# The second attention stage of an eight-stage network, recast into units of eight heads

### What does this kernel compute?

```python
x = concatenate([q, k, v], axis=-1)
ig = (x @ Wi + bi).transpose(0, 2, 1)[..., None]
fg = (x @ Wf + bf).transpose(0, 2, 1)[..., None]
log_f = log_sigmoid(fg)
F = cumsum(log_f, axis=2)                               # along the tokens, per head
log_D = where(tril, F_s - F_t, -inf) + ig_t
max_log_D = max(log_D, axis=-1, keepdims=True)
D = exp(log_D - max_log_D)
C = (qh @ kh.T) / sqrt(16) * D
normalizer = maximum(abs(C.sum(-1)), exp(-max_log_D))
h = (C / (normalizer + 1e-6)) @ vh
hn = (h - mean(h)) * rsqrt(var(h) + 1e-6) * ln_scale    # per head of 16 columns
x = x + hn
```

### What does the change do?

The gates move to 128 rows (32 for each batch: input and forget gates, 16 heads each), with 256 tokens along a row; the two context parts of the gate weights are added first and their product is issued ahead of the layer norm's transposes. A unit is now eight heads of one batch (8 units instead of 64). The scores come from 32-row products with keys masked by parity (as in the first attention stage, `l0`), the key term is the bias of ScalarE's exponential, which reads the spread maximum out of PSUM, the causal mask is a select on GpSimd, and VectorE multiplies pieces of 1024. Normalising and the layer norm of the heads go by batch, partly inside the loop and partly on GpSimd. In the diff, removed lines of the stage are left out.

```diff
...
 def l4_views(k):
-    return {"gates": area(k.small_w, 0, 6, 32), "scale": area(k.small_w, 192, D), "bi": k.small_w[0:A_NH, 448:449],
-            "bf": k.small_w[0:A_NH, 449:450]}
+    return {"gates": area(k.small_w, 680, 6, 48), "scale": area(k.small_w, 192, D), "bi": k.small_w[:, 448:449],
+            "bf": k.small_w[:, 449:450]}
...
+    v1 = area(k.SC, 0, NT, A_NH, 32)
+    kpar = [area(k.SC, 4096 + 2048 * i, KC, TOK) for i in range(2)]
+    ig, fg, nab, F, a, negM, em, ones = (area(k.SC, 8192 + S * i, S) for i in range(8))
+    aT, emT = area(k.SC, 10240, 2, P), area(k.SC, 10496, 2, P)
+    ring = [area(k.WA, 2048 + 1024 * i, 1024) for i in range(8)] + [area(k.SC, 10752, 1024)]
+    sums = [area(k.WA, 1024 * i, 4, S) for i in range(2)]
+    sq = area(k.SC, 11776, 2, D)
...
+    hmu, hvar, hstd = (k.sb(f"l4_{n}", [P, NT * A_NH]) for n in ("hmu", "hvar", "hstd"))
+    UN = 2 * B
+
+    def piece(u, i):
+
+        return ring[(3 * u + i) % 9]
...
@@ -1650,208 +1654,303 @@
         @block.gpsimd
         def _(pool):
             chain = k.pool_chain
...
+            wait_weights(pool, k, "l4")
+            nc.gpsimd.tensor_tensor(wsum[:], v["gates"][:, 2:4, :], v["gates"][:, 4:6, :], ALU.add).then_inc(wsum_ready, 1)
+            for par in range(2):
+                nc.gpsimd.tensor_scalar(kpar[par], k.ctxT[:], k.parity[:, par:par + 1], float(A_HD) ** -0.5, ALU.mult, ALU.mult
+                                        ).then_inc(keys_ready, 1)
+            chain.done(nc.gpsimd.memset(v1[:, :, :, A_HD:32], 0.0))
+            nc.gpsimd.memset(v1[:, :, :, A_HD:A_HD + 1], 1.0).then_inc(ones_ready, 1)
+
+            def causal(u):
+                for i in range(3):
+                    pool.wait_ge(exp_done, 4 * u + (2, 4, 4)[i])
+                    n, width = (8, P) if i == 2 else (4, S)
+                    block_ = piece(u, i).rearrange("p (h n) -> p h n", n=width)[:, :, 0:P]
+                    nc.gpsimd.affine_select(out=block_, in_=block_, compare_op=ALU.is_ge, fill=0.0, base=0,
+                                            pattern=[[0, n], [1, P]], channel_multiplier=-1).then_inc(sel_done, 1)
+
+            def squared(b):
+                h = heads[:, 2 * b:2 * b + 2, :]
+                pool.wait_ge(mean_ready, b + 1)
+                chain.done(nc.gpsimd.tensor_tensor(by_head(h), by_head(h), hmu[:, groups(b)].unsqueeze(2).to_broadcast([P, 2 * A_NH, A_HD]),
+                                                   ALU.subtract))
+                if b:
+                    pool.wait_ge(var_ready, b)
+                nc.gpsimd.tensor_tensor(sq, h, h, ALU.mult).then_inc(sq_ready, 1)
+
+            def scaled(b):
+                h = heads[:, 2 * b:2 * b + 2, :]
+                pool.wait_ge(sq_ready, b + 1)
+                nc.gpsimd.tensor_tensor(h, h, v["scale"].unsqueeze(1).to_broadcast([P, 2, D]), ALU.mult).then_inc(scaled_ready, 1)
+
+            causal(0)
+            for i in range(UN):
+                if i + 1 < UN:
+                    causal(i + 1)
+                if i in (5, 7):
+                    squared((i - 5) // 2)
+                    scaled((i - 5) // 2)
+            squared(2)
+            scaled(2)
+            scaled(3)
+            pool.wait_ge(grown, 1)
+            nc.gpsimd.tensor_tensor(k.x[:, 0:6, :], k.x[:, 0:6, :], heads[:, 0:6, :], ALU.add).then_inc(added, 1)
...
         @block.tensor
         def _(pe):
             wait_weights(pe, k, "l4")
+            pe.wait_ge(wsum_ready, 1)
+
+            def gates(i, wt, src, first):
+
+                for c in range(KC):
+                    for b in range(B):
+                        last = nc.tensor.matmul(bank[2 + i][32 * b:32 * (b + 1), 0:S], wt[:, c, 16 - 16 * i:48 - 16 * i],
+                                                src[:, c, b * S:(b + 1) * S], start=(first and c == 0),
+                                                stop=(not first and c == KC - 1))
+                        if not first and c == KC - 1:
+                            last.then_inc(g_full, 1)
+
+            for i in range(2):
+                gates(i, wsum, k.ctxT, True)
             ln_pe(k, s)
             for i in range(2):
...
+                gates(i, v["gates"], k.xnT, False)
+
...
             for i, r in enumerate((a, em)):
...
+                pe.wait_ge(rows_ready, i + 1)
+                for c in range(2):
+                    last = nc.tensor.transpose(bank[6 + i][:, c * P:(c + 1) * P], r[:, c * P:(c + 1) * P], k.ident[:])
+                last.then_inc(gT_full, 1)
+                if i == 0:
+                    pe.wait_ge(negm_ready, 1)
+
+            def maxima(n):
+
+                u, j = divmod(n, 4)
+                b, c = divmod(u, 2)
+                wait_slot(pe, exp_done, n, 2)
+                for e in range(2):
+                    row = 32 * b
+                    h = 8 * c + 2 * j + e
+                    last = nc.tensor.matmul(bank[4 + n % 2][:, e * S:(e + 1) * S],
+                                            k.ident[row:row + A_NH, row + h:row + h + 1].to_broadcast([A_NH, P]),
+                                            negM[row:row + A_NH, :], start=True, stop=True)
+                last.then_inc(mb_full, 1)
+
+            def products(u, i):
+
+                b, c = divmod(u, 2)
+                t0 = P if i == 2 else 0
+                if u or i == 2:
+                    pe.wait_ge(prod_done, 3 * u + (2 if i == 2 else 0))
+                for par in range(2):
+                    for r in (range(4) if i == 2 else (2 * i, 2 * i + 1)):
+                        last = nc.tensor.matmul(bank[r][:, par * (S - t0):(par + 1) * (S - t0)],
+                                                kpar[par][32 * r:32 * (r + 1), c, b * S + t0:b * S + t0 + P],
+                                                k.xnT[32 * r:32 * (r + 1), c, b * S + t0:(b + 1) * S], start=True, stop=True)
+                        if par == 1:
+                            last.then_inc(qk_full, 1)
 
             def values(u):
...
+                b, c = divmod(u, 2)
+                pe.wait_ge(prod_done, 3 * (u + 1))
+                if u:
+                    pe.wait_ge(sums_ready, u)
+                for half in range(2):
+                    for tc in range(2):
+                        for w in range(4):
+                            h = 4 * half + w
+                            rhs = piece(u, 2)[:, h * P:(h + 1) * P] if tc else piece(u, half)[:, w * S:(w + 1) * S]
+                            last = nc.tensor.matmul(bank[6][32 * w:32 * (w + 1), half * S + tc * P:(half + 1) * S],
+                                                    v1[:, 2 * b + tc, 8 * c + h, :], rhs, start=(tc == 0), stop=(tc == 1))
+                            if half == 1 and tc == 1:
+                                last.then_inc(pv_done, 1)
+
+            def turn_sums(t, at):
+                b, i = divmod(t, 2)
+                pe.wait_ge(sums_ready, 2 * (b + 1))
+                for q in range(4):
+                    last = nc.tensor.transpose(bank[at][:, q * P:(q + 1) * P], sums[b % 2][:, q, i * P:(i + 1) * P], k.ident[:])
                 last.then_inc(turned_full, 1)
+
+            for n in range(4):
+                maxima(n)
+            pe.wait_ge(keys_ready, 2)
+            pe.wait_ge(v1_ready, 1)
+            pe.wait_ge(emT_ready, 1)
+            for i in range(UN):
+                for j in range(3):
+                    if i + 1 < UN:
+                        maxima(4 * (i + 1) + j)
+                    products(i, j)
+                if i + 1 < UN:
+                    maxima(4 * (i + 1) + 3)
+                if i:
+                    values(i - 1)
+                if i >= 3:
+                    if i > 3:
+                        pe.wait_ge(heads_ready, i - 3)
+                    turn_sums(i - 3, 7)
+            values(UN - 1)
+            turn_sums(5, 0)
+            turn_sums(6, 1)
+            turn_sums(7, 2)
 
         @block.vector
         def _(dve):
             chain = k.dve_chain
             wait_weights(dve, k, "l4")
+            nc.vector.memset(ones, 1.0)
             ln_dve(k, s, have_stats=True)
...
+
+            dve.wait_ge(f_ready, 1)
+            nc.vector.scalar_tensor_tensor(nab, fg, -1.0, fg, ALU.mult, ALU.min).then_inc(nab_ready, 1)
+            dve.wait_ge(g_full, 8)
+            nc.vector.tensor_scalar(ig, bank[3][:, 0:S], v["bi"], None, ALU.add)
+            dve.wait_ge(ln_ready, 1)
+            chain.done(nc.vector.scalar_tensor_tensor(fg, fg, 0.0, nab, ALU.min, ALU.subtract))
+            chain.done(nc.vector.tensor_tensor_scan(F, ones, fg, 0.0, ALU.mult, ALU.add))
+            nc.vector.tensor_tensor(a, ig, F, ALU.subtract).then_inc(rows_ready, 1)
+            dve.wait_ge(rows_ready, 1)
+            chain.done(nc.vector.tensor_tensor_scan(nab, a, a, -3e38, ALU.max, ALU.max))
+            nc.vector.tensor_scalar(negM, nab, -1.0, None, ALU.mult).then_inc(negm_ready, 1)
+            nc.vector.tensor_tensor(em, nab, F, ALU.add).then_inc(rows_ready, 1)
```

(201 more changed lines are left out.)

37 lines of the change are left out of this document (8 added, 29 removed).

### What does the profiler show before the change?

How to read it: one execution, slowest core, us unless ns; L and a number is a source line. 1 busy time by engine, 2 the same in 40 slices (tenths; PEclk the granted TensorE clock), 3 DMA queues, 4 the chain that set the end, 5 groups by cost and what they waited for, 6 DMA issues and landing times. The chain is left out here.

```text
span 1871.9 us, 24163 instructions
## 1 busy us (share of the span) xinstructions
PE 1653.7 (88%) x8667; PEld 1251.3 (67%) x8667; DVE 1223.6 (65%) x2558; ACT 932.3 (50%) x1564; POOL 590.8 (32%) x431
## 2 busy tenths in 40 slices
PE   7879889999879899999985999299995699999998
PEld 3546456666644677777761766188884599999997
DVE  5854677677631888888874556845546866666666
ACT  4622345455433888888872222222211455665664
POOL 1000000000010444444442310144540276666664
PEclk9969999999989898898997999599997699999999
DMA  3030100000010000000005000000003021111000
GB/s 129 2 152 0 53 0 1 1 0 1 1 68 1 1 1 1 1 1 1 1 3 211 1 1 1 0 1 1 1 1 115 23 57 46 46 51 46 7 1 23
DMA packets 16327, 49.22 MB, mean 26 GB/s; under 512 B 3656, under 2 KB 4560, under 8 KB 14288
## 3 DMA queue, kind: packets, MB, share of 16 engines
q1 hardware_dynamic: 15056, 47.15, 7.1%
q10 hardware_dynamic: 1152, 0.53, 0.1%
HBM read 46.62 MB, written 1.05 MB: 25 GB/s over the span
## 5 line engine op out<-in xcount | busy, mean ns | idle before, releaser
L2321 DVE SCALAR_TENSOR_TENSOR x_sb<-bank,SC_late_sb,x_sb 128x256 f32<-128x256 f32 x512 | 206.3, 476 | 128.8 <-PE bank L2252 128.8
L2357 POOL TENSOR_TENSOR l_a_lo_sb<-SC_late_sb,l_a_hi_sb 128x512 fp32r<-128x512 f32 x136 | 177.3, 1306 | 64.2 <-ACT SC_late_sb L2342 64.2
L1495 POOL MEMSET ctx_sb<- 90x2048 f32 x1 | 1.8, 1801 | 516.0 <-POOLq L900 516.0
L2252 PE MATMUL bank<-l_w_hi_sb,l_a_hi_sb 128*128 128x256 f32 x544 | 153.7, 282 | 1.1 <-DVE x_sb L2316 1.1
L2252 PE MATMUL bank<-l_w_hi_sb,l_a_lo_sb 128*128 128x256 f32 x544 | 153.9, 283 | 0.0
L2252 PE MATMUL bank<-l_w_lo_sb,l_a_hi_sb 128*128 128x256 f32 x544 | 153.9, 283 | 0.0
L2337 ACT ACTIVATE SC_late_sb<-bank 128x512 f32<-128x512 f32 x136 | 80.2, 590 | 143.2 <-PE bank L2238 143.2
L1509 POOL TENSOR_TENSOR WB_sb<-l_keyexp_sb 128x1035 f32<-128x1035 f32 x32 | 61.6, 1943 | 244.5 <-DVE WB_sb L1450 95.8
L2348 POOL TENSOR_TENSOR l_w_lo_sb<-WA_late_sb,l_w_hi_sb 128x512 fp32r<-128x512 f32 x68 | 88.4, 1302 | 116.8 <-DVE l_w_hi_sb L2274 116.8
L1561 ACT ACTIVATE WA_sb<-bank,l_negm_sb 128x1024 f32<-128x1024 f32 (+1 forms) x96 | 102.5, 1103 | 25.3 <-PE bank L1331 25.2
L2238 PE MATMUL bank<-l_xT_hi_sb,l_w_hi_sb 128*128 128x512 f32 x272 | 107.5, 395 | 0.0
(11 more groups left out here) (406 smaller groups left out, 4413.0 us busy)
## 6 DMA issues: line engine op xcount, KB each, us to landing
WA_late_sb<-experts SPq DMA_DIRECT2D x68, 256.0 KB, 2.7
WB_sb<-l_gu SPq DMA_DIRECT2D x1, 5632.0 KB, 19.6
WB_sb<-l_dn SPq DMA_DIRECT2D x1, 3072.0 KB, 26.4
ctx_sb<-ctx SPq DMA_DIRECT2D x2, 1024.0 KB, 6.6
WB_sb<-l_w SPq DMA_DIRECT2D x2, 1024.0 KB
WA_sb<-l_wq SPq DMA_DIRECT2D x1, 2048.0 KB, 11.6
WA_sb<-l_wo SPq DMA_DIRECT2D x1, 2048.0 KB, 18.2
WB_sb<-l_up_e SPq DMA_DIRECT2D x1, 2048.0 KB, 9.2
```

The source lines that it names most:

```text
L2252: last = nc.tensor.matmul(bank[4 + u % 4][:, m * D:(m + 1) * D], aT[a][:, i % R_AHEAD, t * P:(t + 1) * P], wt[b][:, i % R_SPLIT, D:2 * D], ...
L2321: last = nc.vector.scalar_tensor_tensor(k.x[:, t, :], src[:, m * D:(m + 1) * D], route[:, t, i - R_SHC:i - R_SHC + 1], k.x[:, t, :], ALU.m ...
L2357: nc.gpsimd.tensor_tensor(aT[1][:, i % R_AHEAD, ts], sq[:, g % 4, :], aT[0][:, i % R_AHEAD, ts].bitcast(F32), ALU.subtract).then_inc(a_lo_ ...
```

### How long did it take before?

| what | before |
|---|---|
| median of 3 runs | 1873.86 us (1873.82 to 1874.03) |
| profiled execution, its own time | 1874.04 us |
| profiled execution, span | 1871.9 us |
| busy in the span: PE, DVE, ACT, POOL | 1653.7, 1223.6, 932.3, 590.8 us |
| 1140 to 1150 us, inside the 64 units: PE, DVE, ACT, POOL busy | 10.00, 5.79, 3.10, 0.00 us of 10 |
| granted clock there | 1.00 |
| 1180 to 1200 us, the end of the stage: PE, DVE busy | 0.37, 18.68 us of 20 |
| L1786, VectorE multiply 128x384 out of PSUM | 547 ns |
| L1849, ScalarE exponential 128x384 | 523 ns |
| L1655, GpSimd affine select 128x2048 | 2.01 us |
| L1833, last gate row ready on ScalarE | starts at 1014.43 us |

### What was expected?

The prediction took TensorE to bound the stage's units, with start and end also on the path. Savings of 57 us (units), 30 us (start) and 11 us (end) sum to 98 us, giving about 1775 us, range 1756 to 1794 us.

### Did it help?

The kernel now needs 4.3% less time.

The changed kernel takes 1793.87 us (median of 4 runs, 1792.61 to 1794.66) against 1873.84 us (4 runs, 1873.3 to 1874.03): ratio 0.9573, 95% interval 0.9556 to 0.959, so 80 us faster. The profiled execution has a span of 1792.8 us, before 1871.9 us.

The account below looks back on a forecast made before the run.

Parts of the forecast that it names:

- the 1024-wide multiplication: VectorE's multiplication in the units: about 1.3 us for 1024 elements, 3.9 us a unit, staying under TensorE's time.
- Start: From the stage's start to the first unit: shorter rows and gates on four column groups, about 21 us, 30 us saved.
- The chain behind the layer norm: In the stage's start: rows of 256 instead of 1024 and gates on four column groups shorten it to some 11 us.
- End: From the units to the end of the last addition: about 19 us remain, 11 us saved.
- six of the eight tiles: At the stage's end: six tiles already normalised or centred in part in the loop's shadow; about 19 us remain.
- Units: The stage's units: some 70 us plus 5 us for transposes and filling the pipeline, 75 us instead of 132.6.
- The step that failed: TensorE's time for eight heads, from spreads, products and values: 8.8 us, some 70 us for the stage.
- the spreads: In a unit: spreading the maximum stays whole, about 0.54 us a head, so 4.3 us for eight heads.
- the products: In a unit: 2.3 us for the first two thirds, alternating between two row groups, and 0.7 us for the short third.
- the values: In a unit: the value matmuls, of which half are 128 wide, take 1.5 us.
- The way to a slower end that the prediction named: In the units: engines hand over without overlapping at half clock, 25 us a unit, near 1900 us; chance of slower 0.03.

### Why was the prediction right in direction and 22 us short in the units?

Main cause of the measured 80 us: the stage became 77.3 us shorter (214.5 to 137.2 us), in three parts that follow one another. The units, now of eight heads each, gave 35.5 us because products on 32 rows of TensorE and value matmuls on 32 of its columns run side by side. This was undone on a variant at the upper clock: with all products put on one group of rows and all values on one group of columns, the kernel went from 1782.16 to 1848.99 us and its units from 81.0 to 153.4 us. Some 18 us of the units' growth go with a lower clock; but even at the durations of the upper clock eight units would take about 136 us (81.0 and 54.7 us, an estimate from this variant's rows), no less than the 132.6 us of the old units. The start gave 31.1 us: the products for the gates, 22.7 us behind the layer norm before, now take 1.93 us there (20.9 us of the gain), and the chain on the gate rows, now 256 long instead of 1024, gave 10.2 us. The end gave 10.7 us. These two parts are read from the traces, no run undid them alone.

- Direction and total: forecast 1775 us with a range of 1756 to 1794, measured 1793.87, 0.13 us inside the range. That it lies inside is luck, since nothing in the sum allowed for a lower clock. TensorE bounds the units, as forecast; VectorE, ScalarE and GpSimd stay under it (the 1024-wide multiplication took 1.22 us, forecast 1.3, though the 547 ns for 384 elements it started from give 1.46 when scaled by width).
- Start, from the stage's beginning to the first spread of a maximum: forecast 21 us, measured 20.24; the saving of 30 us was 31.1. The chain behind the layer norm took 9.0 us (991.44 to 1000.42 us), forecast some 11.
- End, from the last values to the last addition: forecast 19 us, measured 19.84; the saving of 11 us was 10.7. Part of this is luck: the forecast counted six of the eight tiles as normalised or centred in part during the units, and the trace has four normalised by then (L1851, four operations up to 1097.58 us).
- Units: forecast 75 us, measured 97.2. This is the term that was mis-sized, and it is the whole miss. The step that failed is the one that took a unit's cost, 8.8 us for eight heads, from matmul times measured at the upper clock, without asking whether the new mix of matmuls would be granted it. It was not: seven units ran at a mean clock of 0.59 and took 11.0 us each, which is 15 of the 22 us. With the spread of the maxima (the matmuls that copy each head's maximum to all 128 partitions) on 128 rows instead of 16, and all else the same, the clock was 1.00, the same units took 8.9 us, and the kernel 1781.16 us; with the matmuls in another order the same two forms took 1782.16 us (128 rows) and 1794.02 us (16 rows). At the upper clock the sizes were about right: in the variant with 128 rows the spreads take 4.2 us (forecast 4.3), the products 2.1 and 0.7 us (2.3 and 0.7), the values 1.4 us (1.5). The other 6 to 7 us are the part ahead of the first product (9.5 us) and the last unit (10.7 us, where products, multiplications and values wait for each other): 20.2 us, where the forecast had 5 us and one unit of 8.8 us.
- A cold start was not the reason: the variant with the maxima on 128 rows began its spreads at 0.50 as well and had 1.00 within 5 us. With eight full-size matmuls ahead of the units, on the changed kernel, the clock was 1.00 when they began, fell within 4 us, and the kernel took 1796.38 us.
- The way to a slower end that the prediction named, a unit handed from engine to engine at half the clock (25 us a unit), came about in its half on the clock only: the engines did overlap.

The Trainium skill, "TensorE: Matmul & The Clock Gate", section "What's actually happening", says that the array's clock is gated by default and that activity lifts the gate, after a monitor's view of how busy TensorE has been. The trace of the changed kernel differs: its TensorE counted as busy for 10.00 us of 10 from 1010 to 1050 us at a clock of 0.50, while with the spread on 128 rows it was busy for 58.94 of 62.20 us at 1.00; here the measurement decides.

What stays open is why the matmuls on few rows leave the clock low. The rows of the spread don't decide it alone: with spreads on 128 rows and all products on one group of 32 rows the clock came down too, to 0.50 in one stretch of 10 us. Nor do 128 rows look like the best form at the upper clock. There the spreads on 16 rows run beside the products, and the one whole unit seen so, in the kernel with the eight extra matmuls, took 8.33 us against 9.60 us for the same unit with 128 rows, where spreads and products run in turn; no run held both through all units.

### What carries over to other kernels?

When a change swaps large matmuls for ones on few rows, don't carry durations over from a stretch at the upper clock: read the granted clock of the new stretch first, since a TensorE that counts as busy throughout can still be at half speed, as here for 40 us. More rows at the same number of columns, even multiplied by zeros, can then be the cheaper form (12.7 us here). Small matmuls on different row or column groups are worth arranging; two orders of issue took the same time here, while putting them all in one place cost 66.8 us.

### What was not expected of the hardware?

- The spread of the maxima, with 127 of 128 weights zero, ran in seven units at a clock of 1.00; with only the 16 rows that carry something, at 0.59.
- Order within a batch of small matmuls did nothing (sixteen value matmuls took 1.51 and 1.55 us), although two neighbours then shared their columns; putting all on the same columns took 5.32 us.
- At the very end VectorE seems to be held up by GpSimd. Timeline of the kernel after:

```profile
1112.73 3.42 POOL L1698 TENSOR_TENSOR x_sb<-x_sb,xn_sb 128x1536 f32<-128x1536 f32 x1 [2.56 <-DVE xn_sb L1878]
1112.95 3.74 DVE L1878 TENSOR_TENSOR xn_sb<-xn_sb,l_hvar_sb 128x512 f32<-128x512 f32 x1
1116.73 0.69 DVE L1902 TENSOR_TENSOR x_sb<-x_sb,xn_sb 128x512 f32<-128x512 f32 x1
```

VectorE's multiply of 512 elements takes 3.74 us beside GpSimd's addition, and its next operation of that size 0.69 us, 3 us less. The stage's end would gain less than that: GpSimd's addition itself ends at 1116.15 us, only 1.3 us ahead of the last one at 1117.42 us. No run took the two apart. The Trainium skill, "SBUF — State Buffer", section "SBUF: two separate sides", says that a GpSimd operation and a VectorE operation with two SBUF inputs, where GpSimd's reads SBUF too, take one shared port pair in turn, the later one blocked for the whole instruction. The trace agrees, as the 3.74 us end 0.5 us behind GpSimd's addition.
